# Two transformer blocks on eight cores: modulation columns on VectorE, layer 1's score stacks by DMA, and another order of steps

**Profile.** How to read it: one execution, slowest core, us unless ns; L and a number is a source line. 1 busy time by engine, 2 the same in 40 slices (tenths; PEclk the granted TensorE clock), 3 DMA queues, 4 the chain that set the end, 5 groups by cost and what they waited for, 6 DMA issues and landing times.

```text
span 276.7 us, 4908 instructions; the slowest of 8 cores (270.3 to 276.7 us)
## 1 busy us (share of the span) xinstructions
PE 243.1 (88%) x1803; PEld 159.1 (57%) x1803; DVE 167.3 (60%) x344; ACT 115.7 (42%) x234; POOL 81.3 (29%) x180
## 2 busy tenths in 40 slices
PE   0589899999997999998998988999999797874996
PEld 0645465353634545557864677786666575443884
DVE  2524994679767657665146898526677836488300
ACT  2024234445456647764522323544426644251431
POOL 4645111061322401631304753102012554502200
PEclk9999997799989999999999999999999959999799
DMA  6980995012004401180000012002330220000000
GB/s 149 266 251 0 125 257 208 1 49 71 3 1 139 167 0 41 13 314 0 1 2 0 0 47 69 0 2 75 109 86 5 66 93 2 0 0 2 0 19 19
DMA packets 12082, 18.36 MB, mean 66 GB/s; under 512 B 1623, under 2 KB 8987, under 8 KB 11803
## 3 DMA queue, kind: packets, MB, share of 16 engines
q1 hardware_dynamic: 12059, 18.06, 23.4%
HBM read 14.12 MB, written 0.26 MB: 52 GB/s over the span
## 4 chain that ended last, share of the span: by engine, by line
PE 66%; DVE 21%; issue 4%; DMA 4%; ACT 2%; POOL 1%; SPq 0%; DVEq 0%; ACTq 0%; POOLq 0%
PE PB L1086 23%; PE A L1086 14%; PE R L1086 12%; PE OA L1086 10%; DVE nmax L828 7%; DMA x<-in_x 2%; DMA qst<-mrow 2%; PE MI L1086 2%; DVE stat L744 2%; DVE tok L755 1%; DVE cmax L937 1%; DVE wide L938 1%; PE MI L1341 1%; DVE cqt L954 1%; DVE x L870 1%
## 5 line engine op out<-in xcount | busy, mean ns | idle before, releaser
L1033 ACT ACTIVATE ring<-A 128x512 f32<-128x512 f32 x96 | 52.1, 595 | 42.9 <-PE A L1086 33.7
L828 DVE TENSOR_REDUCE nmax<-R 128x1 f32<-128x512 f32 (+1 forms) x96 | 61.7, 684 | 10.8 <-PE R L1086 10.2
L1086 PE MATMUL R<-kst,qst 96*128 96x512 bf16 (+1 forms) x128 | 33.7, 336 | 3.3 <-DVE nmax L828 2.3
L1086 PE MATMUL A<-qst,kst 99*128 99x256 bf16 (+1 forms) x256 | 32.0, 255 | 2.4 <-DMA qst<-mrow 2.0
L647 POOL TENSOR_SCALAR mpart<-nmax 128x8 bf16<-128x8 f32 x16 | 3.2, 197 | 90.8 <-DVE nmax L828 55.9
L1086 PE MATMUL OA<-ring,vaug 128*32 128x256 f32 (+1 forms) x512 | 29.3, 347 | 0.0
L1086 PEld LDWEIGHTS A<-qst,kst 99*128 99x128 bf16 x256 | 18.8, 101 | 16.0 <-issue 4.5
L596 POOL TENSOR_SCALAR rstd<-mv 128x2 f32<-128x2 f32 (+1 forms) x12 | 2.4, 197 | 61.1 <-DVE mv L747 61.1
L1086 PEld LDWEIGHTS R<-kst,qst 96*128 96x128 bf16 x128 | 10.8, 98 | 16.3 <-DVE nmax L828 9.2
L1086 PEld LDWEIGHTS OA<-ring,vaug 128*32 128x32 f32 x512 | 13.7, 113 | 10.2 <-issue 5.8
L1068 ACT ACTIVATE wide<-wide 128x512 f32<-128x512 f32 x12 | 7.6, 631 | 16.7 <-DVE wide L938 16.7
(11 more groups left out here) (196 smaller groups left out, 448.6 us busy)
## 6 DMA issues: line engine op xcount, KB each, us to landing
w<-in_w SPq DMA_DIRECT2D x8, 512.0 KB, 5.7
ada_b<-in_ada_b SPq DMA_DIRECT2D x2, 1024.0 KB, 10.1
w_pqc<-in_pqc SPq DMA_DIRECT2D x2, 768.0 KB, 7.8
qst<-qpart SPq DMA_DIRECT2D x24, 64.0 KB, 2.6
rowv<-in_rowv SPq DMA_DIRECT2D x2, 640.0 KB, 7.6
kst<-kpart SPq DMA_DIRECT2D x18, 64.0 KB, 2.6
ada_a<-in_ada_a SPq DMA_DIRECT2D x2, 512.0 KB, 7.1
w_qk<-in_qk SPq DMA_DIRECT2D x2, 512.0 KB, 8.3
```

The lines of the kernel that those rows point to most:

```text
L828: e.tensor_reduce(to, r, AX.X, ALU.max, negate=True).then_inc(s_max, 1)
L1033: e.activation(ring[:, m % RING, :], A[:, m % 2, :], ACT.Exp).then_inc(exp_done, 1)
L1086: return e.matmul(o, l, r, start=start, stop=stop, skip_group_check=True)
```

**Starting point.**

| what | value |
| --- | --- |
| time, median of 3 timed runs | 290.59 us (279.1 to 294.59) |
| profiled execution, its own time | 278.74 us |
| span of the profiled core (slowest of 8) | 276.7 us (cores 270.3 to 276.7) |
| PE busy | 243.1 us (88%) |
| DVE busy | 167.3 us (60%) |
| ACT, POOL busy | 115.7 us (42%), 81.3 us (29%) |
| chain that ended last | PE 66%, DVE 21%, issue 4%, DMA 4% |
| column matmuls of `ada_b` (16 each) | 2.35 us at 43.39 us, 1.92 us at 200.24 us |
| transfers kst<-kpart, qst<-qpart | 18 and 24, 64 KB each, 2.6 us to landing |

**Computes.**

```python
mod = silu(t_emb) @ ada_w + ada_b  # 256 -> 6 * 256
shift_sa, scale_sa, gate_sa, shift_ff, scale_ff, gate_ff = split(mod, 6)
xm1 = ln(x) * (1 + scale_sa) + shift_sa
q, k, v = heads(xm1 @ qkv_w + qkv_b)                    # 16 heads of 16
sa = softmax(q @ k.T * 16 ** -0.5) @ v
x = x + gate_sa * (sa @ sa_proj_w + sa_proj_b)
qc = heads(ln(x) @ q_w + q_b); kc, vc = heads(context @ kv_w + kv_b)
x = x + softmax(mask(qc @ kc.T * 16 ** -0.5)) @ vc @ ca_proj_w + ca_proj_b
xm3 = ln(x) * (1 + scale_ff) + shift_ff
x = x + gate_ff * (gelu(xm3 @ fc1_w + fc1_b) @ fc2_w + fc2_b)
```

**Modification.** Shift and scale columns are no longer made by TensorE. The weights `ada_a` and `ada_b` come transposed (an output feature on each partition), the condition vector is broadcast to all partitions (`silu_r`), and VectorE multiplies the two and accumulates along the row, one instruction for each of the four column halves of a `mod` step. The gates stay on TensorE with a weight tile of their own, `ada_g`, in the place of the step `mod_b`. `mod_a` has no TensorE part any more. The selection matmuls of layer 1 (eight `spread` steps, 48 matmuls, and the second `sel`) go; the steps `k_stack 2` and `q_stack 4` fill these stacks by DMA, in 12 more transfers. The memset of the selection matrix moves to the front of GpSimd's work. `STEPS` is replaced as a whole.

The diff, cut: of `STEPS` the first lines and the stretch at the head of layer 1 are shown; left out are places where only `SPREAD0` falls away and the declarations of semaphores.

```diff
@@ -58,9 +58,7 @@
 
 
 SPREAD = (("k", 0, "v"), ("q", 0, "s"), ("k", 1, "s"), ("k", 2, "v"), ("q", 1, "s"), ("k", 3, "s"),
-          ("k", 4, "v"), ("q", 2, "s"), ("k", 5, "s"), ("k", 6, "v"), ("q", 3, "s"), ("k", 7, "s"),
-          ("k", 0, "v"), ("q", 0, "s"), ("k", 1, "v"), ("q", 1, "s"), ("k", 2, "v"), ("q", 2, "s"), ("k", 3, "v"), ("q", 3, "s"))
-SPREAD0 = 12
+          ("k", 4, "v"), ("q", 2, "s"), ("k", 5, "s"), ("k", 6, "v"), ("q", 3, "s"), ("k", 7, "s"))
 
 
 def taken(n, engine):
@@ -168,6 +164,7 @@
 
 PREP = [("mod_a", 0), ("mod_b", 0), ("cross_kv", 0), ("mod_a", 1), ("context", 1), ("mod_b", 1), ("cross_kv", 1)]
 PREP_P = PREP.index(("mod_b", 1))
+PREP_PE = [what != "mod_a" for what, _ in PREP]
 
 
 
@@ -185,51 +182,49 @@
-silu, stat1 0, load x 0, stat1 1, norm1 0, load cols 0, load const 0, load x 1, norm1 1, turn1 0, prep 0, sel 0,
-load mod_a 0, load qk 0, load v 0, load rows 0, load ones 0, load mod_b 0, load context 0, xt 0, turn1 1, xt 1, k 0,
-k_parts 0, q 0, q_parts 0, k 1, q 1, spread 0, spread 1, k_parts 1, v 0, load kv 0, spread 2, spread 3, rows 0 0,
-k_stack 1, q_parts 2, spread 4, spread 5, rows 0 1, ident, rows 0 2, spread 6, spread 7, rows 0 3, spread 8,
-spread 9, rows 1 0, v 1, rows 1 1, spread 10, max_row 0, load pqc 0, load mod_a 1, q_stack 2, load mlp 0 0,
-spread 11, load mlp 0 1, rows 1 2, scores 0 0, rows 1 3, prep 1, scores 0 1, rows 2 0, values 0 0, values 0 1,
...
-cross_rows 1 1 0, cross_rows 1 1 1, sel 1, norm1 2, cross_turn 1 0 0, cross_turn 1 0 1, turn1 2, xt 2,
-cross_turn 1 1 0, cross_turn 1 1 1, k 2, cross_av 1, k_parts 2, q 2, cross_norm 1 0, cross_norm 1 1, q_parts 4, k 3,
-k_parts 3, q 3, v 2, q_parts 5, spread 12, cross_proj 1, spread 13, spread 14, rows 8 0, spread 15, spread 16,
-q_stack 5, norm3 1, spread 17, spread 18, turn3 1, spread 19, rows 8 1, rows 8 2, fc1 1 0, rows 8 3, rows 9 0,
-fc1 1 1, rows 9 1, rows 9 2, fc1 1 2, max_row 8, fc1 1 3, fc1 1 4, fc1 1 5, fc1 1 6, fc1 1 7, fc2 1 0, scores 8 0,
-rows 9 3, rows 10 0, fc2 1 1, stat1 3, k_stack 3, max_row 9, scores 8 1, rows 10 1, rows 10 2, values 8 0,
-values 8 1, load mlp 1 0, norm1 3, rows 10 3, scores 9 0, load mlp 1 1, turn1 3, xt 3, scores 9 1, rows 11 0, k 4,
...
+stat1 0, norm1 0, ident, silu, stat1 1, norm1 1, turn1 0, load x 0, sel 0, prep 0, turn1 1, xt 0, load cols 0, xt 1,
+k 0, k_parts 0, q 0, q_parts 0, k 1, q 1, spread 0, spread 1, k_parts 1, spread 2, load const 0, rows 0 0, load x 1,
+load mod_a 0, load qk 0, load v 0, spread 3, q_parts 2, spread 4, v 0, rows 0 1, load rows 0, load ones 0,
+load mod_b 0, load context 0, load kv 0, v 1, load pqc 0, spread 5, rows 0 2, spread 6, spread 7, load mod_a 1,
+rows 0 3, spread 8, spread 9, k_stack 1, rows 1 0, spread 10, max_row 0, spread 11, rows 1 1, scores 0 0, rows 1 2,
+rows 1 3, q_stack 2, scores 0 1, rows 2 0, scores 0 2, load mlp 0 0, load mlp 0 1, rows 2 1, rows 2 2, max_row 1,
...
+cross_rows 1 1 1, cross_turn 1 0 0, norm1 2, cross_turn 1 0 1, turn1 2, xt 2, cross_turn 1 1 0, cross_turn 1 1 1,
+k 2, k_parts 2, k_stack 2, cross_av 1, cross_norm 1 0, cross_norm 1 1, q 2, q_parts 4, k 3, q_stack 4, k_parts 3,
+q 3, q_parts 5, cross_proj 1, q_stack 5, v 2, norm3 1, k_stack 3, rows 8 0, turn3 1, rows 8 1, rows 8 2, fc1 1 0,
+fc1 1 1, load mlp 1 0, rows 8 3, fc1 1 2, fc1 1 3, rows 9 0, rows 9 1, fc1 1 4, fc1 1 5, max_row 8, rows 9 2,
+rows 9 3, fc1 1 6, fc1 1 7, scores 8 0, rows 10 0, rows 10 1, fc2 1 0, fc2 1 1, stat1 3, max_row 9, scores 8 1,
+rows 10 2, rows 10 3, values 8 0, values 8 1, take_u 8, norm1 3, rows 11 0, turn1 3, xt 3, scores 9 0, load mlp 1 1,
...
@@ -260,13 +255,16 @@
         w_pqc = sb("w_pqc", [P, L, 3, KC, D])
         w_1 = sb("w_1", [P, KC, DF])
         w_2 = sb("w_2", [P, MC, D])
-        ada_a = sb("ada_a", [P, KC, 2 * D])
-        ada_b = sb("ada_b", [P, KC, 4 * D])
+        ada_a = sb("ada_a", [P, 2 * KC, D])
+        ada_b = sb("ada_b", [P, 2 * KC, D])
+        ada_g = sb("ada_g", [P, KC, 2 * D])
 
         cols = sb("cols", [P, KC + L * NCOL])
         rowv = sb("rowv", [P, L, NROW, D])
         silu_c = sb("silu_c", [P, KC])
+        silu_r = sb("silu_r", [P, D])
         modc = sb("modc", [P, L, 4, KC])
+        raw = sb("raw", [P, 2, 2 * KC])
         colq = sb("colq", [P, L, 2, KC])
         gate = sb("gate", [P, L, 2, D])
         const = sb("const", [P, P + HC])
@@ -458,8 +457,8 @@
         QP = ((0, ALL, R[:, 0, :]), (1, ALL, A[:, 0, :]),
               (0, OWN, half_bank(A[:, 0, :], 0)), (1, OWN, half_bank(A[:, 0, :], 1)))
         QU = ((0, OWN), (0, OTHER), (1, OWN), (1, OTHER), (0, OWN), (1, OWN))
-        K_GATE = (None, 1, None, 5, 6, 7)
-        Q_GATE = (None, 2, 1, 3, None, 5)
+        K_GATE = (None, 1, 4, 5, 6, 7)
+        Q_GATE = (None, 2, 1, 3, 4, 5)
         GATED = [16 * NTERM * (K_GATE.count(i) + Q_GATE.count(i)) for i in range(8)]
 
         def gate_of(g):
@@ -494,6 +491,7 @@
             if what == "x":
                 ld(e, tiles1(i), a["x"].rearrange("(t p) d -> p t d", p=P)[:, TH * i:TH * (i + 1), :], (ld_x0, ld_x1)[i])
             elif what == "cols":
+                ld(e, silu_r, a["cond"].partition_broadcast(P), ld_cols)
                 ld(e, cols, a["cols"], ld_cols)
             elif what == "const":
                 ld(e, const, a["const"], ld_const)
@@ -504,12 +502,14 @@
             elif what == "mod_a":
 
                 if i:
-                    e.wait_ge(prep_full, PREP.index(("mod_a", 0)) + 1)
-                ld(e, ada_a, a[f"ada_a{i}"], ld_ada[2 * i])
+                    e.wait_ge(prep_ready, PREP.index(("mod_a", 0)) + 1)
+                ld(e, ada_a[:, 0:KC], a[f"ada_a{i}"][:, 0:KC], ld_ada[2 * i])
+                ld(e, ada_a[:, KC:], a[f"ada_a{i}"][:, KC:], ld_scale[i])
             elif what == "mod_b":
                 if i:
-                    e.wait_ge(prep_full, PREP.index(("mod_b", 0)) + 1)
+                    e.wait_ge(prep_ready, PREP.index(("mod_b", 0)) + 1)
                 ld(e, ada_b, a[f"ada_b{i}"], ld_ada[2 * i + 1])
+                ld(e, ada_g, a[f"ada_g{i}"], ld_ada[2 * i + 1])
             elif what == "rows":
                 ld(e, rowv[:, i], a[f"rowv{i}"][0:NROW].partition_broadcast(P), ld_rows[i])
                 ld(e, gate[:, i], a[f"rowv{i}"][NROW:].partition_broadcast(P), ld_rows[i])
@@ -650,13 +650,9 @@
                 e.tensor_tensor(m[2], r, m[1], ALU.subtract).then_inc(nm_part, 1)
                 e.wait_ge(nm_part, g + 1)
 
-            def selection(i):
-
-                if i:
-                    e.wait_ge(av_done, products(A0))
-                else:
-                    e.wait_ge(ld_const, 16)
-                link(e.memset(ring.rearrange("p r n -> p (r n)")[:, 0:PARTS * HC * ROWS], 0.0))
+            def selection():
+
+                e.wait_ge(ld_const, 16)
                 eye = ident.rearrange("p (d i) -> p i d", i=HC)
                 for side, terms in enumerate((Q_TERMS, K_TERMS)):
                     for t, k in enumerate(terms):
@@ -687,6 +683,7 @@
             e.memset(ones_pair[0:S, 0:HD], 1.0)
             e.memset(ones_pair[S:, HD:], 1.0).then_inc(filled, 1)
             e.wait_ge(filled, 1)
+            link(e.memset(ring.rearrange("p r n -> p (r n)")[:, 0:PARTS * HC * ROWS], 0.0))
             for step, *i in ORDER:
                 if step == "stat1":
                     p = i[0]
@@ -758,18 +755,28 @@
 
             def prep(k):
                 what, i = PREP[k]
-                e.wait_ge(prep_full, k + 1)
+                if PREP_PE[k]:
+                    e.wait_ge(prep_full, sum(PREP_PE[:k + 1]))
                 if what == "mod_a" or what == "mod_b":
 
                     at = 0 if what == "mod_a" else 2
-                    names = (("shift_a", "scale_a"), ("shift_m", "scale_m"))[at // 2]
-                    e.tensor_tensor(modc[:, i, at, :], PB[:, 0, 0:KC], col(i, names[0], 0, KC), ALU.add)
-                    ins = e.scalar_tensor_tensor(modc[:, i, at + 1, :], PB[:, 0, KC:2 * KC], 1.0, col(i, names[1], 0, KC),
-                                                 ALU.add, ALU.add)
+                    w = (ada_a, ada_b)[at // 2]
+                    e.wait_ge(silu, 1)
                     if what == "mod_a":
                         e.tensor_scalar(colq[:, i, 0, :], col(i, "q", 0, KC), SCALE, None, ALU.mult)
-                        ins = e.tensor_scalar(colq[:, i, 1, :], col(i, "cq", 0, KC), SCALE, None, ALU.mult)
-                    else:
+                        e.tensor_scalar(colq[:, i, 1, :], col(i, "cq", 0, KC), SCALE, None, ALU.mult)
+                    e.wait_ge(ld_ada[2 * i + at // 2], 16 * (at // 2 + 1))
+                    for m in range(2 * KC):
+                        if what == "mod_a" and m == KC:
+                            e.wait_ge(ld_scale[i], 16)
+                        ins = e.scalar_tensor_tensor(w[:, m, :], w[:, m, :], 1.0, silu_r, ALU.mult, ALU.mult,
+                                                     accum_out=raw[:, at // 2, m:m + 1])
+                    link(ins)
```

(104 more changed lines are left out.)

27 lines of the change are left out of this document (6 added, 21 removed).

**Estimate beforehand.** TensorE (13.48 of 15 us) and VectorE (14.04) were seen as busy at layer 1's head. Selections -6, columns -6, VectorE +2.5, start +0.7 gave -8.8 us on 278.7, so 270; likeliest timed 273 us, range 264 to 287.

**Effect.** Slower: a run takes 1.7% more time than it did.

The changed kernel is slower: 283.73 us (median of 5 timed runs, 281.73 to 286.06) against 279.62 us for the kernel before, timed again beside it (279.05 to 294.59, 5 runs). The ratio is 1.0167, with a 95% interval of 1.0113 to 1.0221.

The account below looks back on a forecast made before the run.

Parts of the forecast that it names:

- the new order of steps: Replaced step list of the whole kernel: its effect on the time was counted as zero.
- The strongest way to the other side: Products or stack transfers ahead of row maxima hold up layer 0's attention: 286 us or more; slower by over 2%, chance 0.10.
- The step that failed: Head of layer 1: transfers of 2.6 us each, covered by the previous chain's work, replace selection matmuls; gain 6 us.
- The columns' term, -6 + 2.5 us: Later three modulation places: TensorE loses some 6 us of column matmuls; VectorE products add 5 us, half counted.
- The start: First modulation columns: VectorE normalises until 12.7 us, columns ready at 14.4 us or later for 14.0; loss 0.7 us.
- the row of a product of that size: Profile row used to price VectorE's 128x256 products: 424 ns each, four products, so 1.7 us a place.

**Why the prediction was wrong.**

The forecast was 273 us, nearly 9 us less, with 62% for faster by over 2%. Measured was a kernel slower by 1.7% (1.0113 to 1.0221). That is still inside the stated range of 264 to 287 us, but on the other side: the steps of the forecast that were to give the gain failed. The work was counted rightly and hardly any of it was worth its time.

**The main cause of the slower kernel is the new order of steps, which the forecast had counted as zero.** With the old step list and all the rest of the change the kernel took 279.28 us against 277.75 before, ratio 1.0040 (0.9994 to 1.0086): the order alone makes 1.3% of the 1.7%. Of the way from the forecast (8.8 us of a profiled 278.7, 3.2% less) to the measured time it is the smaller part: the other 3.6 of 4.9 points are that the two moves gave no gain with the old order either. One place where the order costs is shown by moving one pair of GpSimd's bias additions out of the way: 1.0083 (1.0018 to 1.0149), half of the loss by the point estimates, though the intervals overlap. In the changed kernel these additions (2.47 us) run beside VectorE's normalisation of the context, which takes 2.48 us instead of 0.40 (before one of the two ran there, and it took 1.27 us); TensorE waits 2.67 us for it, and on all eight cores its clock falls to half during the wait or about 1 us behind it, for 3.4 or 6.8 us. With the additions earlier five of the eight had none of it there, and the stretch up to the second cross-attention residual went from 148.6 to 144.4 us. The strongest way to the other side had named the order, but as products or transfers in front of row maxima; it was GpSimd beside VectorE, and TensorE's clock behind that. What else in the order costs is open.

**The step that failed is that MLP and attention work covers the transfers which replace the selection matmuls; it was worth 6 us in the sum.** With the old step list and both moves the head of layer 1 took 23.3 us instead of 19.2, with 48 matmuls less in it. Twelve transfers keep the one queue 8.0 us, since each is issued behind the other, and the first layer-1 rows wait 2.5 to 3.3 us for the queries' stack. The forecast had looked at the 2.6 us from issue to landing of a single transfer and not at the queue. At the waits TensorE's clock fell to half for 10 to 14 us, and matmuls that take 1.03 us took 1.92. With 18 useless matmuls put into the waits the half clock there was gone and the head took 20.5 us; the kernel took 276.04 us against 276.86 (0.9976, 0.9933 to 1.002), which is no slower than before and not shown to be faster. And with the selection matmuls put back into the changed kernel the ratio was the same, 1.0167 (1.0086 to 1.0249). The selections had been costly matmuls that filled a gap.

The Trainium skill tells of this in TensorE: Matmul & The Clock Gate, section "HAM oscillation — how this bites in real kernels": a kernel whose TensorE waits for a DMA between short pieces of work drops to the half clock and starts each next piece cold. The traces here agree in kind: clock 0.72 in the window with the waits, 1.00 with the same waits filled. The waits in the Trainium skill's case are 3 to 5 us; here none of these was over 3.3 us.

**The columns' term, -6 + 2.5 us, was right in its prices and came back in part.** With the columns alone on VectorE the stretch from the first key matmul to the second cross residual was 145.6 us instead of 147.5, with both moves 144.4; so 2 to 3 us were won there, where the sum had 3.5 for all three later places. The last of the three, at 200 us, shows no gain (87.9 and 87.8 us behind the head for 87.1 before). A product took 0.41 us, as the row of a product of that size said.

**The start was put at a loss of 0.7 us and measured 2.1 us in the changed kernel.** The forecast's own times, columns ready at 14.4 us for 14.0, make 0.4 us. Two things were mis-sized. The condition vector is broadcast to all partitions, 128 KB ahead of the second half of x, whose statistics then start at 10.1 instead of 7.2 us (medians over the cores); with that load behind x they started at 7.2 us again, and the first key matmul at 14.6 us, which is sooner than the 15.2 us of the kernel before: by these medians the place of this load is the whole of the loss. And the products take 0.66 us here, not 0.42, while GpSimd builds the selection matrix. On the other side the change moves a memset out from beside the normalisation, which the forecast had not counted: 0.85 us for it instead of 2.51. Whether the late start carries through to the end is not shown: with the load behind x the ratio was 1.0162 (1.0075 to 1.025).

**What hides in all terms is the clock.** The forecast priced removed work at full clock and idle time at its own length. The mean granted clock of the cores was 0.963 to 0.987 before and 0.957 to 0.975 on six cores of the changed kernel (cores 4 and 5 ran at 0.81 behind 167 us); 1% of the mean over 275 us is 5.5 us at half clock. Waits are not all that stands in front of it. In the kernel before the column matmuls themselves do; core 1, two groups of TensorE's matmuls and then the window of the stretch at half clock, in which TensorE is busy 6.82 of 6.82 us and the granted clock is 0.50 (the last number but two):

```profile
43.39 2.35 PE L1086 MATMUL PB<-silu_c,ada_b 128*128 128x1 f32 x16
45.60 3.76 PE L1086 MATMUL PB<-ada_b,silu_c 128*128 128x512 f32 x4
44.66:51.48 6.82, 6.82 (x24) 3.25 (x27) 1.62 (x5) 1.09 (x2) 0.65 (x4) 0.50 0.10 42
```

On the eight cores the clock falls eleven times between 42 and 77 us, each time within the column matmuls or less than 0.8 us behind them. The forecast gave them no such price. But the clock did not stay up when they went: with the columns alone on VectorE three cores have no half clock up to 150 us and five have 6.8 us of it from 51 to 54 us on, behind a wait of 1.0 us. By the mean over the cores it is 5.1 us up to the second cross residual instead of 6.8, so an estimate from these two numbers puts 0.9 us of the 1.9 us won there down to the clock.

**What to carry to other kernels.**

Before work is taken from an engine that is 88% busy, ask what waits stand next to it: removed matmuls turn into idle time where the next step waits for a transfer or another engine, and on TensorE such gaps can be paid a second time in the clock behind them. Price a group of transfers by the time that the queue needs to issue all of them, and where the wait can't be removed, try cheap matmuls in it: here they shortened the stretch from 23.3 to 20.5 us. When many steps are reordered at once, look for pairs on GpSimd and VectorE that now run beside each other, and test the order by itself.
